# Two layers of linear attention: paired heads in layer 0's inverse, and layer 1's front work moved into its mixing

**Trace summary.** The page is one execution under the profiler, slowest core; times in us unless marked ns, Lnnn a source line. Parts: engine busy times, 40 slices in busy tenths (PEclk is TensorE's granted clock), DMA queues, the critical chain, the costliest instruction groups (busy, mean ns, idle before and its releaser), DMA issues. The chain is left out here.

```text
span 786.6 us, 10144 instructions; the slowest of 8 cores (772.0 to 786.6 us)
## 1 busy us (share of the span) xinstructions
PE 655.7 (83%) x3724; PEld 573.3 (73%) x3724; DVE 458.7 (58%) x1014; ACT 377.8 (48%) x922; POOL 56.7 (7%) x42
## 2 busy tenths in 40 slices
PE   4689998998988966887987788988896767775997
PEld 3568987997977955675876777977796656764776
DVE  1474555746645232222197879798979898465331
ACT  2456574674583352121375557554845474343420
POOL 1100010010001002000000300030003000300000
PEclk9989999999999998877677787787779989879899
DMA  7730300300000003300258000030101000100400
GB/s 171 239 95 1 94 1 28 94 2 27 2 1 27 2 1 76 122 1 0 33 162 201 20 27 15 1 121 6 36 1 41 0 1 8 33 1 4 150 0 14
DMA packets 40381, 36.56 MB, mean 46 GB/s; under 512 B 15321, under 2 KB 30508, under 8 KB 40332
## 3 DMA queue, kind: packets, MB, share of 16 engines
q1 hardware_dynamic: 40332, 35.91, 16.7%
HBM read 35.65 MB, written 0.26 MB: 46 GB/s over the span
## 5 line engine op out<-in xcount | busy, mean ns | idle before, releaser
L2482 DVE SCALAR_TENSOR_TENSOR s_act_in<-s_pre,s_conv_all,s_act_in 128x256 f32<-128x256 f32 x144 | 76.1, 588 | 10.0 <-ACT s_act_in L2279 9.7
L1087 DVE SCALAR_TENSOR_TENSOR d_qkv<-d_pre,d_conv_all,d_qkv 128x256 f32<-128x256 f32 x144 | 61.9, 494 | 5.4 <-ACT d_qkv L948 4.9
L2123 PE MATMUL psum<-s_sq,s_lefts 128*128 128x128 f32 x224 | 42.9, 352 | 12.9 <-DVE s_sq L2590 7.7
L720 PE MATMUL psum<-hT,h_w_in 128*128 128x256 f32 x192 | 47.8, 402 | 5.0 <-ACT d_v_tok L963 3.3
L2067 PE MATMUL psum<-s_pairs_level,s_uj 128*128 128x128 f32 x224 | 36.5, 310 | 18.2 <-DVE psum L2537 17.5
L2123 PEld LDWEIGHTS psum<-s_sq,s_lefts 128*128 128x128 f32 x224 | 38.0, 247 | 18.4 <-issue 7.3
L780 PE MATMUL psum<-d_X,d_a_all 128*128 128x128 f32 x384 | 47.5, 277 | 2.9 <-ACT d_X L970 2.5
L2067 PEld LDWEIGHTS psum<-s_pairs_level,s_uj 128*128 128x128 f32 x224 | 31.8, 218 | 22.1 <-issue 14.4
L780 PEld LDWEIGHTS psum<-d_X,d_a_all 128*128 128x128 f32 x384 | 44.8, 192 | 4.2 <-issue 3.1
L1137 DVE COPY_PREDICATED d_X<-lower_pair_masks,psum 128x256 f32<-128x256 uint32 x40 | 19.8, 495 | 48.0 <-PE psum L810 48.0
L720 PEld LDWEIGHTS psum<-hT,h_w_in 128*128 128x128 f32 x192 | 37.6, 203 | 11.2 <-ACT d_v_tok L963 4.1
(11 more groups left out here) (370 smaller groups left out, 1479.3 us busy)
## 6 DMA issues: line engine op xcount, KB each, us to landing
ahead<-L_ffn_routed_w SPq DMA_DIRECT2D x2, 1408.0 KB, 14.0
h_w_in<-L_attn_wq SPq DMA_DIRECT2D x4, 512.0 KB, 4.1
h_w_in<-L_attn_wk SPq DMA_DIRECT2D x4, 512.0 KB, 6.0
h_w_in<-L_attn_wv SPq DMA_DIRECT2D x4, 512.0 KB, 7.4
h_w_o<-L_attn_wo SPq DMA_DIRECT2D x4, 512.0 KB, 3.9
h_w_in<-L_attn_Wk SPq DMA_DIRECT2D x4, 512.0 KB, 5.2
h_w_in<-L_attn_Ww SPq DMA_DIRECT2D x4, 512.0 KB, 6.3
h_w_in<-L_attn_Wq SPq DMA_DIRECT2D x4, 512.0 KB, 5.6
```

What stands on the lines that cost most here:

```text
L720: last = nc.tensor.matmul(out, w_qkv[:, w, k, h * P:(h + 1) * P], c.hT[:, k, :], start=k == 0, stop=k == KD - 1)
L1087: nc.vector.scalar_tensor_tensor(to, pre[:, w, h, tap:tap + T], conv_all[:, w, tap, m * HG + h:m * HG + h + 1], to, ALU.mult, ALU.add).the ...
L2123: last = nc.tensor.matmul(bank_of(r, l % 2), lefts[:, l, r, :], right_pair(aT[:, half * HG, :], r % 2 * P, BANK_KIND, l), start=True, stop ...
L2482: nc.vector.scalar_tensor_tensor(to, pre[:, p % 2, h, at:at + T], conv_all[:, min(w, V), m * HG + h, tap:tap + 1], to, ALU.mult, ALU.add). ...
```

**Timings so far.**

| what | us |
|---|---|
| time, median of 2 runs (791.84 and 815.44) | 803.64 |
| profiled execution, its time | 788.65 |
| profiled execution, span of its slowest core (core 0) | 786.6 |
| spans of the eight cores | 772.0 to 786.6 |
| TensorE matmuls busy | 655.7 (83%) |
| VectorE busy | 458.7 (58%) |
| ScalarE busy | 377.8 (48%) |
| GpSimd busy | 56.7 (7%) |

**Task.**

```python
# layer 0: gated delta rule, 16 heads of 128, x is (256, 256) on a core
q, k, v = (silu(causal_conv4(h @ w)) for w in (wq, wk, wv))     # k and q are normalised
g = -exp(a_log) * softplus(h @ wfa @ wfb + dt_bias);  beta = sigmoid(h @ wb)
for t:  S = S * exp(g[t]);  S += beta[t] * k[t] (v[t] - k[t] S)^T;  o[t] = q[t] S
x = x + (rmsnorm(o) * silu(h @ wga @ wgb)) @ wo

# layer 1: gated slot attention, 16 heads, 128 slots
q, k, v, w = (silu(causal_conv4(h @ W)) for W in (Wq, Wk, Wv, Ww));  w = l2norm(w)
g = log_sigmoid(h @ Wf1 @ Wf2);  beta = sigmoid(h @ Wb)
for t:  Sk = Sk * exp(g[t]) + k[t] (beta[t] w[t])^T;  Sv = Sv * exp(g[t]) + (beta[t] w[t]) v[t]^T
        o[t] = softmax(q[t] Sk * SCALE) Sv
x = (rmsnorm(o) * norm_w * sigmoid(h @ Wg1 @ Wg2 + bg2)) @ Wo
```

**Modification.** Layer 0. Heads 2 and 3 of each group of four have their tokens in mirrored order inside each chunk (their projections read a mirrored hT, their masks and decays are mirrored, their per-token scalars are turned by one product at the start). In levels 2 to 6 a unit of an upright head and one of a mirrored head share one product: the blocks that the one needs lie where the other needs none. A has its blocks mixed by GpSimd ahead of time, XT when ScalarE copies it. The output of mirrored heads is turned with a product by the mirror matrix in place of a transpose. Three taps stand before level 1 where two stood, and the later ones shift.

```diff
-                    for level in range(1, NL):
-                            for i in range(half * HG, (half + 1) * HG):
-                                last = nc.tensor.matmul(bank_of(i, 4), a_all[:, i, :], X[:, i, :],
-                                                        start=True, stop=True)
+                    for level in range(2, NL):
+                        for half in range(2):
+                            pe.wait_ge(X_step, X_STEPS * n + x_steps(level - 1, half))
+                            pe.wait_ge(mixed, MIXES * n + 2 * (level - 2) + half + 1)
+                            for pair in range(HG // 2):
+                                last = nc.tensor.matmul(c.psum[:, 4 + half, pair * P:(pair + 1) * P],
+                                                        a_mixed[:, level - 2, half * HG // 2 + pair, :],
+                                                        paired(X[:, 0, :], half, level, pair), start=True, stop=True)
+                            last.then_inc(y_done, 1)
+                            for i in range(half * HG, (half + 1) * HG):
+                                last = nc.tensor.transpose(bank_of(turned(i), 0), X[:, i, :], c.ident)
+                            last.then_inc(XT_turned, 1)
...
-                                    last = nc.tensor.matmul(bank_of(i, 6), XT[:, i, :], y[:, level % 2, i, :],
-                                                            start=True, stop=True)
+                                    last = nc.tensor.matmul(c.psum[:, 6 + half, pair * P:(pair + 1) * P],
+                                                            XT_mixed[:, half * HG // 2 + pair, :], left, start=True, stop=True)
...
-            return {0: (1, 2), 1: (3,), 2: (5, 6), 3: (7, 9), 4: (10,), 5: (11,)}.get(level, ())
+            return {0: (1, 2, 3), 1: (5,), 2: (6, 7), 3: (9,), 4: (10,), 5: (11,)}.get(level, ())
...
+                    pool.wait_ge(a_ready, U * n + U)
+                    for level in range(2, NL):
+                        for half in range(2):
+                            nc.gpsimd.tensor_copy(by_pair(a_mixed[:, level - 2, 0, :], half * KIND, level),
+                                                  paired(a_all[:, 0, :], half, level)).then_inc(mixed, 1)
```

```diff
-    ORDER = (K, W, Q, V)
-
-    IN_BANK = (6, 4, 6, 0)
+    ORDER = (W, K, Q, V)
+
+    IN_BANK = (2, 6, 2, 0)
+    FIRST_IN_BANK = (2, 6, 4, 0)
...
-                        to = conv_in(w)[:, h, :]
-                        at = 2 * PAD - tap if h // 2 else tap
-                        nc.vector.scalar_tensor_tensor(to, pre[:, p % 2, h, at:at + T],
-                                                       conv_all[:, min(w, V), m * HG + h, tap:tap + 1],
+                        x = c.psum[:, bank + h // 2, (h % 2) * T:(h % 2 + 1) * T]
+                        to = act_in[:, w, h, :]
+                        if h // 2:
+                            to, x = to[:, 0:T - shift], x[:, shift:T]
+                        else:
+                            to, x = to[:, shift:T], x[:, 0:T - shift]
+                        nc.vector.scalar_tensor_tensor(to, x, conv_all[:, min(w, V), m * HG + h, tap:tap + 1],
                                                        to, ALU.mult, ALU.add).then_inc(conv_step, 1)
...
-                        if l == 1 and ahead:
-                            pe.wait_ge(pre_ready, 4 * n + 7)
-                            decay_logits(n + 1)
-                        if ahead2 and l in (1, 3):
-
-                            project(0, n + 2, 6, (l // 2,))
+                        if ahead:
+                            if l == 0:
+                                decay_logits(n + 1)
+                            elif l == 3:
+                                turn_w(n + 1)
+                            elif l == NL - 2:
+                                multiply_pairs(n + 1)
+                                turn_v(n + 1)
...
+                def turn_w(m):
+
+                    pe.wait_ge(w_squared, m + 1)
+                    pe.wait_ge(conv_step, convolved(2, m))
+                    for i in range(U):
+                        h = i // HG * 2 + i % 2
+                        last = nc.tensor.matmul(c.psum[:, SUMS_BANK, i:i + 1], w_sq[:, h, place_of(h, i // 2 % 2)],
+                                                c.ones[:, 0:1], start=True, stop=True)
+                    last.then_inc(w_summed, 1)
+                    pe.wait_ge(gates_ready, 4 * m + 4)
+                    for i in range(U):
+                        last = nc.tensor.transpose(bank_of(i, 6), chunk(W, i), c.ident)
+                    last.then_inc(w_turned, 1)
...
-                    nc.scalar.activation(firsts[:, 0:2, :, 0], steps[:, 0:2, 1:P + 1], ACT.Exp).then_inc(gates_ready, 1)
+                    nc.scalar.activation(firsts[:, 0:2, :, 0], steps[:, 0:2, 1:P + 1], ACT.Sigmoid).then_inc(gates_ready, 1)
...
                 def mixing(n, ahead):
-                    act.wait_ge(gate_exp, n + 1)
-                    nc.scalar.activation(gate[:, :, :], gate[:, :, :], ACT.Ln, bias=1.0).then_inc(gate_log, 1)
-                    act.wait_ge(gate_log, n + 1)
-                    nc.scalar.activation(gate[:, :, :], gate[:, :, :], ACT.Exp, scale=-1.0).then_inc(gate_ready, 1)
+                    act.wait_ge(gate_copied, n + 1)
+                    for h in range(HG):
+                        last = nc.scalar.activation(gate[:, h, :], gate[:, h, :], ACT.Sigmoid,
+                                                    bias=bias_all[:, n * HG + h:n * HG + h + 1])
+                    last.then_inc(gate_ready, 1)
...
-                        if n is not None:
-                            dve.wait_ge(w_turned, m + 1)
-                            nc.vector.tensor_copy(w_tok[:, :, :], c.banks(6, 2, P)).then_inc(w_copied, 1)
-                        dve.wait_ge(w_copied, m + 1)
-                        nc.vector.tensor_tensor(w_sq, w_tok[:, :, :], w_tok[:, :, :], ALU.mult).then_inc(eps_added, 1)
-                        dve.wait_ge(eps_added, 3 * m + 1)
-                        nc.vector.tensor_reduce(sums[:, :], w_sq, AX.X, ALU.add).then_inc(eps_added, 1)
+                    multiply_blocks(m)
+                    begin_lefts(m)
                     if n is not None:
+                        add_eps(0, n)
+                    next_lefts(m, 0)
+                    if n is not None:
+                        normalise(0, n)
+                    next_lefts(m, 1)
```

More of the change, by code:

```diff
@@ L40 @@
 W2_AHEAD = 6
-BASE = 5
+BASE = 7
+FIRST_MATS = 5
 PART = 32
@@ L767, in step @@
                         for i in range(half * HG, (half + 1) * HG):
-                            last = nc.tensor.transpose(bank_of(i, 2), XT[:, i, :], c.ident)
+                            last = nc.tensor.transpose(bank_of(i, 2), XT[:, turned(i), :], c.ident)
                         last.then_inc(X_turned, 1)
@@ L821, in step @@
                     for i in range(HG):
-                        last = nc.tensor.matmul(bank_of(i, 2), XT[:, i, :], v_tok[:, i, :], start=True, stop=True)
+                        last = nc.tensor.matmul(bank_of(i, 2), XT[:, turned(i), :], v_tok[:, i, :], start=True, stop=True)
                     last.then_inc(w_done, 1)
@@ L854, in step, with turn_output @@
                         turn_k(n + 1)
+                    def turn_output(half):
+                        for i in range(HG):
+                            unit = half * HG + i
+                            if i < HG // 2:
+                                last = nc.tensor.transpose(bank_of(unit, 1), o[:, unit, :], c.ident)
+                            else:
+                                last = nc.tensor.matmul(bank_of(unit, 1), o[:, unit, :], c.mirror, start=True, stop=True)
+                        last.then_inc(o_turned, 1)
                     pe.wait_ge(o_normed, 2 * n + 1)
@@ L858, in step @@
                         pe.wait_ge(pre_ready, 3 * (n + 2) + Q + 1)
-                    for i in range(HG):
-                        last = nc.tensor.transpose(bank_of(i, 1), o[:, i, :], c.ident)
-                    last.then_inc(o_turned, 1)
+                    turn_output(0)
                     pe.wait_ge(u_ready, 2 * n + 2)
@@ L879, in step @@
                             pe.wait_ge(o_normed, 2 * n + 2)
-                            for i in range(HG, U):
-                                last = nc.tensor.transpose(bank_of(i, 1), o[:, i, :], c.ident)
-                            last.then_inc(o_turned, 1)
+                            turn_output(1)
                             if ahead:
@@ L2016, in project, with turn_lefts @@
                         last.then_inc(projected, 1)
+                def turn_lefts(n, l):
+                    if l == NL - 1:
+                        pe.wait_ge(left_done, LEFT_STEPS * n + 2 * NL)
+                        pe.wait_ge(left_copied, NL * n + NL - 1)
+                    elif l == NL - 2:
+                        pe.wait_ge(added, n + 1)
+                    else:
```

(92 more changed lines are left out.)

757 lines of the change are left out of this document (375 added, 382 removed).

**Estimate beforehand.** The prediction took TensorE to bound layer 0's inverse and VectorE to bound layer 1. Its terms summed as 790 - 26 + 3 - 32 + 3 - 2 = 736 us, range 710 to 768.

**Effect.** The kernel now needs 5.1% less time.

| | before | after |
|---|---|---|
| time, us, median (runs) | 791.51 (10) | 768.07 (11) |
| least time of one run | 785.54 | 744.14 |
| ratio, 95% interval | | 0.9486 (0.9379 to 0.9594) |
| span of the profiled execution | 786.6 | 766.3 |
| core that needed the least time | 772.0 | 722.4 |

The kernel is faster by about 5%, some 40 us. The ratio leaves out executions in which one die ran at a lower clock than the other, and is therefore not the ratio of the medians (0.970).

The account below looks back on a forecast made before the run.

Parts of the forecast that it names:

- Layer 0, predicted 26 less 3 us: Layer 0's inverse: packing two heads saves about 26 us over 5 levels and 4 steps; mirroring gives back about 3 us.
- 1.3 us a level: Levels 2 to 6 of layer 0's inverse: up to 2 us of TensorE saved, counted as 1.3 us after exposed copies.
- the 3 us charged for the mirrored inputs: Layer 0: mirrored projections' inputs, turned per-token values and four mirror products in place of transposes cost about 3 us.
- the 2 us expected at the start: Start of the kernel and fewer copies: 2 us less.
- The prediction's way to a slower kernel: Layer 0's thinner inverse falls to clock 0.78, eating 23 us; layer 1's projections wait for taps; chance of slower 0.04.
- Layer 1, predicted 32 less 3 us: Layer 1: about 8 us a step in four steps, 32 us, less 3 us for held banks and longer level waits.
- The front: Layer 1, stretch between mixing and levels where TensorE is full: moving work out takes 6 us a step off.
- The mixing: Layer 1: turning w and V and the pair products move in, replacing a projection that moves out; no cost was listed.
- The taps' source in PSUM: Layer 1's taps: one operand in PSUM removes most of the excess time beside GpSimd, 4 us a step.
- Banks held until the taps end: Layer 1: held banks, together with longer waits in the levels, cost 3 us in all.
- VectorE bounds the old layer 1: Layer 1 before the change: VectorE sets the pace, 53.6 of 64 us busy.
- Its 810 us: Whole kernel, if layer 0's clock loss eats 23 us and layer 1's projections wait some 5 us a step more.

Follow-up runs that it names:

- its second profile: The whole change run again, unaltered, on another chip, beside a kernel before of 796.55 us (median of 7): 749.11 us (4 runs).

**Why the prediction came out as it did.**

The prediction was 736 us, 54 less than the 790 it started from, with a range of 710 to 768. The comparison gives about 40 us less; the median is 768.07, a hair above the range's upper end, and a core that was never at the clock of 0.81 after the change gained 49.7 us. The direction and most of the mechanism held. The step that failed was to take the gain for the same on every core, and two terms of layer 1 were mis-sized in opposite directions, so that its total came out right partly by luck.

- **The main cause.** Both halves of the change shorten the path, and they nearly add up. Taking in each kernel only the cores with the highest mean clock (0.93 before, 0.92 with either or both halves), the median time of a core was 772 us before, 751 with only layer 0's half, 748 with only layer 1's half (four cores) and 724 with both: 21, 24 and 48 us less. Layer 0's half halves the y and z products of levels 2 to 6 on TensorE, which sets that stage (those five levels of one step took 19.8 us in place of 26.0). Layer 1's half shortens a step from 78.4 to 70.8 us, with VectorE busy for 58.2 us of it in place of 68.8. With the taps reading a copy in SBUF again, a step was 4.4 us longer; the other 3 us a step, of the work that was moved and of the operations that VectorE lost, no run took apart.
- **Layer 0, predicted 26 less 3 us, measured 20.6 on core 6.** TensorE was the bound, as said, and the forecast of 1.3 us a level is what the second step's five levels gained on the mean (6.3 us), though not evenly: 1.7 and 1.8 us in levels 4 and 5, 0.7 in level 3 and 0.5 in level 6, whose y copy now waits for ScalarE's silus (it began at 141.88 us, its products at 139.32). The work up to the second step gained 8.7 us (the 3 us charged for the mirrored inputs and the 2 us expected at the start are not seen apart in it), the second and third step 5.5 us each, and the last only 1.0. There level 1, which isn't packed, took 6.9 us in place of 3.8, from 229.7 us on, at a granted clock of 0.51 between 230 and 240 us; before, it ran at 1.00. The prediction's way to a slower kernel had named a thinner inverse that loses its clock; it was real in this one stretch.

```profile
229.74 3.68 PE L837 MATMUL psum<-d_X,d_a_all 128*128 128x64 f32 x16 [0.40 <-DVE d_scores L1202]
233.21 3.62 PE L847 MATMUL psum<-d_y,d_XT 128*128 128x64 f32 x16
...
230.00:240.00 10.00, 10.00 (x49) 10.00 (x50) 2.49 (x3) 1.92 (x5) 0.45 (x2) 0.51 0.00 0
```

- **Layer 1, predicted 32 less 3 us, measured 29 on core 6 (8.3 + 22.5 - 1.8).** The total is right, its parts are not. The front gave 12 us a step and not 6. The mixing, for which nothing was charged because the products moved into it were to replace a projection, took 4.7 us back: the column sums and the turn of w stand ahead of the growth of the weights, at half clock, and VectorE waits 4.30 us for them. The taps' source in PSUM was worth 4 us a step by the prediction; with the taps reading a copy in SBUF a step took 75.1 us in place of 70.7, copies of ScalarE included. Banks held until the taps end cost nearly nothing: the levels rose by 0.5 us. That VectorE bounds the old layer 1 could not be read from the row that was given for it, where TensorE is busier (57.9 us against 53.6, at a clock of 0.78); it is borne out by steps that hardly shorten at a higher clock, 80.0 to 81.2 us at 0.75 to 0.78 against 78.4 at 0.93.
- **The step that failed: the sum of the undisturbed path was given as the time of the kernel.** The kernel's time is its slowest core's. In the profiled execution six cores went through layer 0 at clock 0.81, and core 0 began the dense layers at 307.8 us where core 6 began them at 283.6: 24 us, more than the whole gain of layer 0. Before, no core was at 0.81 in layer 0. Core 0 was so in the dense layers and layer 1, and so it did again after the change: from the first cast of the dense layers to layer 1's first own pairs it took 129.3 us before (core 6: 118.7) and 125.9 after (core 6: 110.4). So core 0 gained 20.3 us in place of 49.7. In the old layer 1, which VectorE sets, the lower clock cost at most 3 us a step (core 6 took 80.0 us at a mean of 0.76 and 77.4 at 0.81, and with only layer 0 changed a step took 78.3 and 78.4 at 0.93); the new one is less sheltered, 74.6 us at 0.79 against 70.8.
- **The forecast's own way to a slower kernel.** It had the clock eat layer 0's 23 us, and its figure was right in size. Its reason, the thinner inverse, does not fit the falls that began at 31 and before 51 us, ahead of the first packed product. Its 810 us needed waits in layer 1 that didn't come, and its terms, 23 us and 5 us in each of four steps on top of 736, give 779; 810 counts layer 1's gain as lost too, without a reason.
- **What stays open.** Not what the lower clock costs, but what starts it. It isn't the contents of the packed products (on zeros a pair of cores fell as well, and on core 0 it fell before the first mixed block existed), nor the unbroken score products (two cores that started theirs 0.9 us apart kept 1.00 for 70 us more, and three pairs fell at 31 us, ahead of any). Within the first 250 us it came to 14 of the 24 pairs in the six profiles with the new layer 0, and to none of 8 pairs in the two with the old one, one of which is the kernel before. That points to the new layer 0, but the two kinds were not profiled on the same chips in equal number, and no run shows which part of it does.

**What to carry to other kernels.**

A path that is shortened on the engine that sets it leaves more of the time to that engine's clock: here 0.81 of the clock cost at most 3 us of a step of 78 where VectorE set the pace, 24 us of 284 where TensorE did, and 15 of 110 in the dense layers and what follows them. So look at every core before a profile of one is read. Work that is moved out of a full stretch is not free where it lands: price it at the clock of the stretch it moves into, and put it behind the operation that the others wait for. And an operand left in PSUM can save more than its copy: besides 16 ScalarE copies of 1.02 us each, it saved VectorE 10.7 us of taps, which ran at their undisturbed speed beside GpSimd.

**What the runs showed of the hardware.**

- The granted clock of 0.81 came to two neighbouring cores at a time and stayed for about 160 us: on core 0 of the changed kernel from 51 to 210 us, with two short stretches at 0.50 in it, and on core 6 of its second profile from 31 to 189. In kernels with the new layer 0 it first came at 31, 51, 122 or 180 us or only in the dense layers, and it came with zeros in the packed operands as well. On cores 0 and 1 of the changed kernel it came a second time.
- Products of one output column are not cheap: 16 passes took 3.41 us at clock 0.50, 213 ns each, with 3.53 us of weight loads beside them, almost as much as the 16 passes of 128 columns behind them (3.71 us).
- Four taps of 256 columns beside GpSimd took 3.60 us with both tensors in SBUF, and four of 253 took 1.64 us with one in PSUM, the time that they take alone (1.64 to 1.66 us).
